# A graph layer on one core: the order of small jobs inside the loop over edge chunks

## The diff under test

VectorE, in the body for chunk t: before, it did extras(t), one-hot(t+1), front(t+1), across(t+1), numerators(t+1), add_window(t-1). Now it does front(t+1), across(t+1), add_window(t-1), extras(t), one-hot(t+2), numerators(t+1). One more one-hot matrix is built ahead of the loop. TensorE, between the products of step(t): decay behind product 1 (was 7), move behind 2 (was 10), tails behind 3 (as before), the branch for wide chunks behind 4 (was ahead of the step), carries behind 5 (was 8), the transposes of phase mix behind 6 (was 5).

```diff
-        MOVE_AT = 10
+        MOVE_AT, TAILS_AT, EXTRAS_AT, CARRIES_AT = 2, 3, 4, 5
...
-                            one_hot((u + 1) % SLOTS, t, w, (u + 1) % SLOTS, extra_ready)
+                            one_hot((u + 2) % SLOTS, t, w, (u + 2) % SLOTS, extra_ready)
...
                 one_hot(0, 0, 0, 0)
+                one_hot(1, 1, 0, 1)
                 front(0, 0, 0)
...
                 def body(t, i, u, phase, more):
                     k = i * 2 + u - 1
-                    add_extras(t, u)
                     if more:
-                        one_hot((u + 1) % SLOTS, t + 1, 0, (u + 1) % SLOTS)
                         front(t + 1, i + (u + 1) // SLOTS, (u + 1) % SLOTS)
                         across(t + 1, (u + 1) % SLOTS)
+                    add_window(t - 1, (u - 1) % SLOTS)
+                    add_extras(t, u)
+                    if more and (u < SLOTS - 2 or not isinstance(t, int)):
+                        one_hot((u + 2) % SLOTS, t + 2, 0, (u + 2) % SLOTS)
                     if phase == "kv" and u:
                         kv_variance(k, u - 1)
                     if more:
                         numerators(t + 1, (u + 1) % SLOTS, lambda: get_factor(t, u))
                     else:
                         get_factor(t, u)
-                    add_window(t - 1, (u - 1) % SLOTS)
...
-                            pe.wait_ge(prep, PREP * t + PREP)
                             for c in range(CHUNK_COLS):
-                                last = nc.tensor.matmul(psum[:, MORE, 0:ROW], onehot[:, (u + 1) % SLOTS, c], rows[:, u, c],
+                                last = nc.tensor.matmul(psum[:, MORE, 0:ROW], onehot[:, (u + 2) % SLOTS, c], rows[:, u, c],
...
-                        if c == 7:
+                        if c == 1:
                             nc.tensor.matmul(psum[:, SMALL, 16:16 + HEADS], ones_b[:], decay[:, u],
...
-                        if more and c == 3:
+                        if more and c == TAILS_AT:
                             tails(t + 1)
...
-                        if c == 5:
+                        if c == CARRIES_AT + 1:
                             for n, z in pair:
                                 transposes(n + NODE_TILES, z, KEYS, z * DIM)
-                        if more and c == 8:
+                        if c == EXTRAS_AT:
+                            extra_windows(t, u)
+                        if more and c == CARRIES_AT:
                             carries(t + 1, (u + 1) % SLOTS)
...
-                    extra_windows(t, u)
                     step(t, u, between_products)
```

## What the kernel has to compute

```python
xn = _layernorm(x)
feat_all = jnp.einsum('ni,rhid->rnhd', xn, conv_weights)
feat_src_e = feat_all[edge_type, edge_src]
e = leaky_relu(el + er)                      # el, er: per edge and head
m = segment_max(e, edge_dst)
ex = jnp.exp(e - m[edge_dst])
h = segment_sum(ex / segment_sum(ex)[edge_dst] * feat_src_e, edge_dst)
...
k, v = _inst_norm(k), _inst_norm(v)
dots = jnp.einsum('bhnd,bhne->bhde', k, v)
out = jnp.einsum('bhnd,bhde->bhne', q, dots) / n @ w_out + b_out
x = x + h + h_bias + out
x = x + ffn(_layernorm(x))                   # top-k routed
```

## Where the time went without the edit

| what | us |
|---|---|
| median of three executions (1783.87 to 1788.27) | 1787.31 |
| the profiled execution | 1790.57 |
| its span in the profile | 1788.5 |
| TensorE busy in the span | 1363.4 |
| VectorE busy | 1153.4 |
| GpSimd busy | 1039.6 |
| ScalarE busy | 510.7 |
| VectorE, one-hot matrix of a chunk (L867), each | 2.2 |
| VectorE, rows times numerators (L858), each | 4.2 |

### One profiled run, no edit

How to read it: one execution, slowest core, us unless ns; L and a number is a source line. 1 busy time by engine, 2 the same in 40 slices (tenths; PEclk the granted TensorE clock), 3 DMA queues, 4 the chain that set the end, 5 groups by cost and what they waited for, 6 DMA issues and landing times. The chain is left out here.

```text
span 1788.5 us, 21667 instructions
## 1 busy us (share of the span) xinstructions
PE 1363.4 (76%) x5656; PEld 972.7 (54%) x5657; DVE 1153.4 (64%) x2651; ACT 510.7 (29%) x1265; POOL 1039.6 (58%) x1085
## 2 busy tenths in 40 slices
PE   6999990478877877788778777877887778804897
PEld 4888880345544555455445444545555555603675
DVE  8556999767666665676667666665666656587311
ACT  2653440233223232322233223222212212121321
POOL 3434005576677676776777677676677777300751
PEclk9999995689888898998889888898989889856999
DMA  9975665343334333433343334333344444110320
GB/s 353 414 257 219 253 267 187 83 108 99 101 101 109 99 103 99 108 102 98 104 107 103 101 103 107 100 103 95 89 108 107 109 107 108 32 53 0 88 71 17
DMA packets 82088, 222.35 MB, mean 124 GB/s; under 512 B 34309, under 2 KB 41625, under 8 KB 76209
## 3 DMA queue, kind: packets, MB, share of 16 engines
q0 software_dynamic: 50240, 134.39, 27.8%
q1 hardware_dynamic: 27122, 52.76, 8.8%
q10 hardware_dynamic: 4608, 34.08, 4.7%
HBM read 165.03 MB, written 56.14 MB: 124 GB/s over the span
## 5 line engine op out<-in xcount | busy, mean ns | idle before, releaser
L760 POOL DMA_INDIRECT rows_mem<-features,feat_idx x945 | 900.2, 953 | 479.1 <-issue 282.9
L1118 PE MATMUL psum<-rows_mem,work 128*128 128x260 f32 x1890 | 593.6, 444 | 48.4 <-DVE rows_mem L858 46.2
L1118 PEld LDWEIGHTS psum<-rows_mem,work 128*128 128x128 f32 x1890 | 378.0, 216 | 172.4 <-DVE rows_mem L858 76.8
L858 DVE TENSOR_TENSOR rows_mem<-rows_mem,psum 128x3900 f32<-128x3900 f32 x63 | 264.2, 4194 | 0.0
L613 PE MATMUL psum<-rows_mem 128*128 128x260 f32 x960 | 223.2, 388 | 5.7 <-ACT rows_mem L515 5.2
L867 DVE SCALAR_TENSOR_TENSOR work<-psum,block_base,dst_f 128x1920 f32<-128x1920 f32 x63 | 139.7, 2218 | 113.2 <-issue 112.8
L613 PEld LDWEIGHTS psum<-rows_mem 128*128 128x128 f32 x960 | 180.7, 192 | 32.9 <-ACT rows_mem L515 5.9
L1095 PE MATMUL psum<-wide,max_f 128*4 128x128 f32 x126 | 27.9, 309 | 153.9 <-DVE max_b L821 153.3
L838 DVE TENSOR_TENSOR reach_f<-first_run,psum 128x60 f32<-128x60 f32 (+1 forms) x63 | 13.7, 217 | 199.9 <-PE psum L1102 199.9
L1188 PE MATMUL psum<-work,misc 128*128 128x512 f32 x240 | 122.9, 638 | 0.0
L1019 ACT ACTIVATE psum<-arg 128x64 f32<-128x64 f32 x63 | 14.3, 228 | 345.1 <-DVE arg L853 345.1
(11 more groups left out here) (280 smaller groups left out, 2004.5 us busy)
## 6 DMA issues: line engine op xcount, KB each, us to landing
features<-rows_mem ACTq DMA_DIRECT2D x30, 1040.0 KB, 5.9
heads_of_runs<-work SPq DMA_DIRECT2D x1, 15120.0 KB, 73.8
work<-heads_of_runs SPq DMA_DIRECT2D x9, 1680.0 KB, 9.1
rows_mem<-features,feat_idx POOLq DMA_INDIRECT x945, 2.8
x_res<-in_x SPq DMA_DIRECT2D x1, 3072.0 KB, 13.4
out<-x_res SPq DMA_DIRECT2D x2, 1280.0 KB
acc<-in_edges SPq DMA_DIRECT2D x1, 2362.5 KB, 50.2
rows_mem<-in_conv ACTq DMA_DIRECT2D x2, 1040.0 KB, 7.7
```

The source lines that it names most:

```text
L760: pool.indirect_dma_start(out=rows[0:real, u, c], out_offset=None, in_=features, in_offset=bass.IndirectOffsetOnAxis(ap=feat_idx[0:real, n ...
L858: dve.tensor_tensor(row4, row4, hc(ex).rearrange("p h c -> p c h").unsqueeze(3).to_broadcast([P, CHUNK_COLS, HEADS, HEAD_COLS]), ALU.mult) ...
L1118: last = nc.tensor.matmul(psum[:, SUMS + u, 0:ROW], onehot[:, u, c], rows[:, u, c], start=(c == 0), stop=(c == CHUNK_COLS - 1))
```

## Forecast, written ahead of the run

The loop between VectorE and TensorE was taken to bound phase kv at 59.7 us a round. Winning 1.4 us in each of 14 rounds (20 us), less 2 us for the additional one-hot, gave 1769 us, range 1742 to 1796 us.

## On the chip

The changed kernel takes 1874.28 us (median of four, 1872.31 to 1879.62) against 1785.71 us for the kernel before (now the median of four; the one after three was 1787.31): ratio 1.05, 95% interval 1.0473 to 1.0527. It is slower by 88.6 us, where 18 us faster was forecast. The profiled span is 1870.2 us.

What follows compares the result with a forecast made beforehand.

Steps and rivals of the forecast that it cites:

- the bound: Phase kv: the loop VectorE to TensorE and back sets a round at 59.7 us; at most 46 us to be had.
- what each chunk gains and loses at the upper clock: Phase kv: about 5 us won behind the jump, about 3 us lost in the second chunk, the third even.
- A win of 1.4 us a round: Phase kv: net of the three chunks, from a range of 0.5 to 2 us a round; times 14 is 20 us.
- the 4 us for addition and one-hot matrix between the scans and the numerators: VectorE: addition 0.84 us and a second part about half that, matrix 2.2 us, with gaps, filling the wait for carries.
- the term for TensorE's clock: Third chunk of a round: 1.5 us worse if TensorE's clock sags in its longer idle time, otherwise even.
- the likeliest case: Whole kernel: 1.4 us a round won, 1769 us; chance of faster by over 0.3%: 0.63.
- the wait for the tails: VectorE: comes back in phase kv, but not behind the jump, where issue holds VectorE 6.8 us anyway.
- The strongest case for slower: TensorE idles ahead of every step; lower clock delays each chunk 1.5 us: 1833 us; chance of slower 0.22.

## Afterwards

### Why the prediction was wrong

**Main cause.** With both jobs of VectorE moved (the addition of the sums and the next one-hot matrix), TensorE finishes a chunk's work and then idles in one piece until VectorE has multiplied the next chunk's rows: 5.3 us a chunk (90.0 us in 17 waits). In the kernel before only 0.8 us a chunk stood at that place (14.9 us in 18 chunks); the rest of its 4.3 us of idle time lay elsewhere in the chunk. Behind the long gap the granted clock is 0.50 to 0.55 instead of 1.00, and the products at the head of the next step, which stand ahead of the tails and so on the critical chain, take up to 1.8 times as long. Filling that idle time with products whose results nobody uses held the clock up and brought the kernel from 1874.28 to 1793.78 us: 80.5 us of the 87 us lost (1874.28 against 1787.05 us) come back. The other 7 us were not taken apart. They hold the additional one-hot matrix at the start (2.2 us), and a clock that with the fill was 0.97 from 500 to 1200 us, not 1.00.

The Trainium skill, page "TensorE: Matmul & The Clock Gate", section "Why this matters for your kernels", says that idle gaps of TensorE between bursts of matmuls take it back to the half rate. The trace agrees: behind 3.4 to 6.7 us of idle time a first product took 1.24 us, behind 0.8 us it took 0.70.

**Right: the bound.** Phase kv was said to be set by the loop between VectorE and TensorE, at 59.7 us a round of three chunks, with GpSimd's gathers at 56.4 us as the floor. The two halves of the change run by themselves show it: with the one-hot matrix alone moved the kernel took 1738.59 us, with the addition alone 1742.34 us, and in both GpSimd's waits for the sums fell from 59.5 us to 9 or 10 us, and a round to 56.1 and 56.6 us. About 46 us were to be had, and either half takes them (48.5 and 44.7 us).

**Right in direction, about 1 us short in size: what each chunk gains and loses at the upper clock.** The forecast was 5 us won behind the loop's jump, 3 us lost in the chunk with the projection, and nothing in the third. With the fill, the means of 13 rounds went from 25.4 to 21.5 us (3.9 won), from 16.5 to 20.4 (3.9 lost) and from 17.8 to 18.0 (0.2 lost).

**Wrong, small: the net of that.** A win of 1.4 us a round was counted. At the upper clock it is nothing: 59.7 us a round before and 59.8 with the fill. The term that was short is the 4 us for addition and one-hot matrix between the scans and the numerators. From the end of the scans to the end of the matrix they take 4.9 to 5.2 us (759.13 to 764.34 in the first chunk shown), because the gap ahead of the matrix is 1.06 to 1.39 us there against 0.34 before.

**Wrong, decisive: the clock.** The step that failed is the term for TensorE's clock: "or 1.5 us worse if TensorE's clock sags", which allowed for the sag in the third chunk alone and left it out of the likeliest case. It came in all three: 2.8, 1.6 and 1.4 us in the round with and without the fill, and 5.0 us a round over 14 rounds (64.8 against 59.8). Also the wait for the tails was said not to come back behind the jump; it was 2.15 us there, and 0.44 us with the fill. The strongest case for slower had named just this mechanism, TensorE idle ahead of every step and its first products at the lower level. It gave 1833 us, 41 us short of the measured time, because it took 4.5 us a round for the clock, where 80.5 us over 15 rounds are 5.4, and still counted the 1.4 us won. It should have been the likeliest case. The trace of the kernel before had the evidence: behind 3.13 us of waiting for the scans, the clock granted from 737 to 742 us was 0.66. And a sum over rows of that kernel says that the idle time ahead of the steps would grow: TensorE has nine products left behind the carries, about 4.5 us, and VectorE needs 4 us for addition and matrix, 1.9 for the numerators and 4.2 for the rows before the next step may begin. That is over 5 us of idle time in a chunk without other work.

**Why both together lose what either alone wins.** The clock is not all of it: even with the fill, both halves together took 51 to 55 us longer than either half alone. VectorE's wait for the carries was 8.6 us a round (51.7 us in six rounds of the kernel before). The addition with its gaps fills it in part, the matrix as well; together, 4.9 to 5.2 us a chunk or 15 us a round, they overfill it. What does not fit is time in which VectorE works alone and TensorE has nothing left; before, the same work ran beside TensorE's first products. With the fill, the wait for the carries has only changed its place: VectorE waits 51.5 us for the tails in six rounds. That the overfilling alone makes up the 51 to 55 us is argued from these waits; no run takes it apart.

### What to carry to other kernels

Two engines that hand a chunk back and forth have a wait on each side; filling the one engine's wait with work that used to run beside the other engine only pays up to the length of that wait, so sum both sides before moving more than one job. Where the idle time of TensorE grows, or is gathered into one piece, ahead of products on the critical chain, charge those products at the lower clock, from rows of the same trace that follow such a gap. When a change has two movable halves, time each alone: here each gave 2.5% and together they cost 5%.

### What the runs showed of the hardware

- Useless products made the kernel 4.3% faster (1874.28 to 1793.78 us): 840 more matmul records, TensorE busy 1496.8 us instead of 1409.2, and a mean granted clock of 0.922 instead of 0.842. That idle TensorE time costs that much was not expected.
- What the lower clock costs depends on what waits for the products behind the gap. With the addition alone moved the granted clock was 0.87 from 500 to 1200 us, below the 0.89 of the kernel before, and the kernel was 45 us faster.
- The longest single gap does not tell everything: in the kernel before, TensorE idled 1.65 us, worked 0.7 us and idled 2.38 us, and the masks' transposes behind that took 0.99 us instead of 0.60.
- VectorE's idle time behind the loop's jump, 6.2 to 6.8 us before, is 5.2 to 6.7 us in the other kernels, whether the one-hot matrix or the front's first addition comes first. What it consists of is not shown.
- The one-hot matrix starts 0.27 us behind the scans when it follows them directly, and 0.89 to 1.39 us late behind the addition or the variance, with the same branch between. The cause is open.
